# One-hot matrices of the row table with the assignments innermost, in pairs

**Trace summary.** The page is one execution under the profiler, slowest core; times in us unless marked ns, Lnnn a source line. Parts: engine busy times, 40 slices in busy tenths (PEclk is TensorE's granted clock), DMA queues, the critical chain, the costliest instruction groups (busy, mean ns, idle before and its releaser), DMA issues.

```text
span 790.7 us, 21195 instructions
## 1 busy us (share of the span) xinstructions
PE 645.2 (82%) x7600; PEld 558.5 (71%) x7601; DVE 494.3 (63%) x1027; ACT 333.3 (42%) x944; POOL 371.5 (47%) x258
## 2 busy tenths in 40 slices
PE   1414668999999999759999997129999999999984
PEld 1314657998999998237888885018999999999931
DVE  6897897554554454157898988973545544554514
ACT  2977976444444444013232323026444444444400
POOL 0004166888888885210101000022888888888520
PEclk9755898999999999978999997558999999999996
DMA  9995722465666443810000003003444444444383
GB/s 300 374 373 173 222 41 50 99 126 113 133 119 120 93 74 41 233 53 2 2 0 0 0 2 107 1 27 121 67 73 73 70 71 71 74 71 73 48 222 123
DMA packets 72583, 79.79 MB, mean 101 GB/s; under 512 B 6304, under 2 KB 64928, under 8 KB 72160
## 3 DMA queue, kind: packets, MB, share of 16 engines
q0 software_dynamic: 22656, 30.95, 24.0%
q1 hardware_dynamic: 49888, 48.35, 18.7%
HBM read 48.08 MB, written 31.20 MB: 100 GB/s over the span
## 4 chain that ended last, share of the span: by engine, by line
PE 59%; DVE 16%; issue 8%; DMA 7%; ACT 5%; SPq 3%; ACTq 1%; DVEq 1%; POOLq 0%; POOL 0%
PE PS L819 55%; DMA expert_sums<-A,place 3%; PE PS L876 3%; ACT A L719 2%; DMA A<-expert_sums 2%; DVE W L1234 2%; DVE A L1386 2%; DMA W<-w 1%; SPq L452 1%; DVE A L1586 1%; DVE A L1383 1%; ACT A L601 1%; DVE A L1445 1%; DVE A L1297 1%; SPq L454 1%
## 5 line engine op out<-in xcount | busy, mean ns | idle before, releaser
L819 PE MATMUL PS<-A,W 128*128 128x128 f16 (+1 forms) x3796 | 249.2, 228 | 16.5 <-DVE W L1234 11.9
L819 PEld LDWEIGHTS PS<-A,W 128*128 (+1 forms) x3796 | 240.8, 107 | 23.4 <-DVE W L1234 12.8
L529 POOL DMA_INDIRECT A<-xn_rows,token x118 | 162.5, 1377 | 184.0 <-DVE token L1409 124.1
L819 PE MATMUL PS<-W,A 128*128 (+1 forms) x1898 | 237.9, 281 | 5.6 <-issue 3.0
L547 POOL DMA_INDIRECT expert_sums<-A,place x118 | 195.9, 1660 | 73.9 <-issue 40.0
L719 ACT ACTIVATE A<-PS,b1s 128x128 f32<-128x128 f32 x600 | 161.6, 391 | 158.2 <-PE PS L819 155.3
L819 PEld LDWEIGHTS PS<-W,A 128*128 128x128 f16 (+1 forms) x1898 | 191.9, 104 | 32.8 <-issue 5.8
L1445 DVE CAST A<-A 128x1280 f16<-128x1280 f32 x58 | 51.8, 893 | 191.2 <-ACT A L719 191.2
L819 PE MATMUL PS<-A 32*128 32x128 f32 (+3 forms) x1248 | 66.4, 284 | 31.6 <-DVE A L1386 24.8
L1447 DVE TENSOR_TENSOR A<-A 128x1280 f16<-128x1280 f32 x58 | 86.6, 1493 | 2.0
L819 PEld LDWEIGHTS PS<-A 32*128 32x128 f32 (+3 forms) x1248 | 52.5, 152 | 43.3 <-DVE A L1386 29.8
(11 more groups left out here) (162 smaller groups left out, 424.0 us busy)
## 6 DMA issues: line engine op xcount, KB each, us to landing
W<-w SPq DMA_DIRECT2D x24, 640.0 KB, 11.2
A<-expert_sums SPq DMA_DIRECT2D x16, 512.0 KB, 7.5
expert_sums<-zeros SPq DMA_DIRECT2D x2, 2304.0 KB, 18.7
expert_sums<-zeros SPq DMA_DIRECT2D x12, 384.0 KB
xn_rows<-A SPq DMA_DIRECT2D x8, 512.0 KB, 7.0
A<-b SPq DMA_DIRECT2D x2, 1536.0 KB, 7.6
X<-x SPq DMA_DIRECT2D x4, 512.0 KB, 6.1
out<-X SPq DMA_DIRECT2D x8, 256.0 KB, 2.5
```

The costliest lines, as they stand in the source:

```text
L529: nc.gpsimd.indirect_dma_start(XG[q][:, u * D:(u + 1) * D], None, xn_dram[:, :], bass.IndirectOffsetOnAxis(ap=token[:, at:at + 1], axis=0) ...
L819: return nc.tensor.matmul(out_, l, r, start=start, stop=stop_, skip_group_check=True)
```

**Timings so far.**

- median of 3 runs: 794.55 us (792.15 to 795.28)
- span of the profiled execution (the page gives no other time for it): 790.7 us
- TensorE busy (PE): 645.2 us, 82%
- VectorE busy (DVE): 494.3 us, 63%
- ScalarE busy (ACT): 333.3 us, 42%
- chain that ended last, by engine: PE 59%, DVE 16%, issue 8%, DMA 7%, ACT 5%
- of it, line 1386 and line 1383 (the comparisons): 1% and 1%

**Computes.**

```python
x = x + 0.5 * ffn(layernorm(x))      # call 0
x = x + attn(layernorm(x))           # linear attention, 16 heads, chunks of 128
x = x + 0.5 * ffn(layernorm(x))      # call 1

def ffn(x):                          # E = 12 experts, K = 3 per token, I = 640
    probs = softmax(x @ Wr + br)
    top_vals, top_idx = top_k(probs, K)
    ew = softmax(top_vals)
    for e in range(E):
        sel = top_idx == e
        w_e = sum(where(sel, ew, 0)) / max(sel.sum(), 1)
        h = relu(x @ w1[e] + b1[e]) @ w2[e] + b2[e]
        out += sel.any(-1) * w_e * h
    phi = sigmoid(relu(mean(out) @ Wp1 + bp1) @ Wp2 + bp2)
    return out * (1 - 0.8 * (phi > 0.7))
```

**Patch.** The three one-hot buffers get the assignment as the innermost index inside a group of 12. The counter is stored twice side by side (`iota_2`), and the comparison is written over pairs of assignments: in the output, the counter and the key the innermost pair has step 1. ScalarE reads and writes runs of 3 elements in every 12, and TensorE reads both operands of its 48 products with a step of 12 elements. The number of instructions is the same.

```diff
-        iota_h = sb("iota_h", [P, P], F16)
+        iota_2 = sb("iota_2", [P, P, 2], F16)
...
-        OHB = carve(ASSIGN * NT, F16, at=0).rearrange("p (a n) -> p a n", a=ASSIGN)
+        OHB = carve(ASSIGN * NT, F16, at=0).rearrange("p (g n a) -> p g n a", a=GROUP, n=NT)
...
-        OHA = carve(ASSIGN * P, F16, at=xn_at).rearrange("p (a n) -> p a n", a=ASSIGN)
-        OHR = [carve(GROUP * NT, F16).rearrange("p (a n) -> p a n", a=GROUP) for _ in range(2)]
+        OHA = carve(ASSIGN * P, F16, at=xn_at).rearrange("p (g n a) -> p g n a", a=GROUP, n=P)
+        OHR = [carve(GROUP * NT, F16).rearrange("p (n a) -> p n a", a=GROUP) for _ in range(2)]
...
-                        ins = nc.scalar.activation(OHB[:, at * K:(at + 1) * K, :], OHR[g % 2][:, i * K:(i + 1) * K, :],
+                        cols = slice(i * K, (i + 1) * K)
+                        ins = nc.scalar.activation(OHB[:, g, :, cols], OHR[g % 2][:, :, cols],
                                                    ACT.Identity, scale=const("token1")[:, at:at + 1])
...
-                        ins = matmul(bank[3][:, 0:NT], OHA[:, a, :], OHB[:, a, :], a == 0, a == ASSIGN - 1)
+                        ins = matmul(bank[3][:, 0:NT], OHA[:, g, :, a - GROUP * g], OHB[:, g, :, a - GROUP * g], a == 0, a == ASSIGN - 1)
...
-                v.tensor_copy(iota_h[:, :], const("iota_p"))
+                v.tensor_copy(iota_2[:, :, :], const("iota_p").unsqueeze(2).to_broadcast([P, P, 2]))
...
+                def marks(into, n, key):
+
+                    twos = [P, n, GROUP // 2, 2]
+                    return v.tensor_tensor(into.rearrange("p n (h s) -> p n h s", s=2),
+                                           iota_2[:, 0:n, :].unsqueeze(2).to_broadcast(twos),
+                                           key.rearrange("p (h s) -> p h s", s=2).unsqueeze(1).to_broadcast(twos),
+                                           ALU.is_equal)
+
                 for g in range(ASSIGN // GROUP):
                     pairs = slice(g * GROUP, (g + 1) * GROUP)
                     if g >= 2:
                         dve.wait_ge(marked, 4 * f + g - 1)
-                    v.tensor_tensor(OHR[g % 2], iota_h[:, 0:NT].unsqueeze(1).to_broadcast([P, GROUP, NT]),
-                                    DB[:, pairs].unsqueeze(2).to_broadcast([P, GROUP, NT]),
-                                    ALU.is_equal).then_inc(raw_ready, 1)
-                    v.tensor_tensor(OHA[:, pairs, :], iota_h[:, :].unsqueeze(1).to_broadcast([P, GROUP, P]),
-                                    DM[:, pairs].unsqueeze(2).to_broadcast([P, GROUP, P]),
-                                    ALU.is_equal).then_inc(onehot_ready, 1)
+                    marks(OHR[g % 2], NT, DB[:, pairs]).then_inc(raw_ready, 1)
+                    marks(OHA[:, g], P, DM[:, pairs]).then_inc(onehot_ready, 1)
```

**Outcome.**

| | before | after |
|---|---|---|
| median of 9 runs | 792.77 us (788.84 to 795.28) | 787.64 us (784.99 to 790.58) |
| span of the profiled execution, and its time after | 790.7 us | 787.1 us, 788.94 us |

What follows compares the result with a forecast made beforehand. VectorE and the chain behind it were taken to set the time until the table of rows is found. Sum: 794.5 - 4.4 (second call) - 1.0 (first call) = 789.1 us, range 786.3 to 792.8.

Steps and rivals of the forecast that it cites:

- The doubled rate, four pairs of comparisons in 5.2 us: Second FFN call, VectorE: 16-bit operands with step 1 halve a comparison's streaming; a pair goes from 2.48 to about 1.3 us.
- VectorE itself would read the table of the second call, and TensorE's and ScalarE's step of 12 elements would take back some tenths; gain 4.4 us: Second call: VectorE could read the table at 519.75 instead of 524.41 us; about 4.7 us, less some tenths for step-12 reads.
- ScalarE is nearly full in the first call, so its later conversions hardly move; gain 1 us: First call: ScalarE also squares weights, 1.25 us per group, and with the markings is nearly full; 1 us counted there.
- Behind both, TensorE bounds the blocks and keeps the gain: After the table reads of both calls: TensorE sets the time of the blocks, so the gain stays in the total.
- The way to the other side, products of 286 ns: Step-12 reads slow each of TensorE's 48 multiplies to 286 ns, a 32-bit one's cost; time 800 us; slower given 0.05.

**Why the prediction was right, and which steps missed.**

In each of the two calls VectorE makes eight comparisons, ScalarE marks their results, and TensorE sums 48 products of them into the table of rows, which VectorE then reads. The main cause of the gain is the rate of the comparisons. With all three operands at 16 bits and step 1 a comparison of 1536 elements takes 0.95 us instead of 1.75, one of 708 takes 0.52 instead of 0.89, and the delay from the first comparison to the read of the table, summed over both calls, fell from 25.78 to 20.41 us. With the same new layout and only the counter spread with step 0 they took 1.75 and 0.89 us again, the delay was 25.78 us again, and the kernel took 792.7 us against 794.2 for the kernel before, a ratio of 0.9987 whose interval holds 1. With the old layout and the key stored twice, so that step 1 came from the other operand, the comparisons were fast, the delay was 18.79 us, and the kernel took 786.8 us against the same 794.2.

The forecast was a gain of 5.4 us and 789.1 us. The gain in the traces, summed over the two reads of the table, was 5.37 us, by the medians 5.1 us and by the ratio 5.7 us (4.2 to 7.2). The 1.5 us between 789.1 and the measured 787.64 come from the base: the forecast was made from a median of 794.55 us of three runs, which nine runs put at 792.77, 1.8 us lower. That the sum came so close is luck in part: two misses, 0.7 us too much in the second call and 0.6 us too little in the first, cancel.

- **The doubled rate, four pairs of comparisons in 5.2 us.** Right: 5.32 us in the second call. The operations behind them, which the forecast calls three, are five; its 2.2 us for them is right.
- **VectorE itself would read the table of the second call, and TensorE's and ScalarE's step of 12 elements would take back some tenths; gain 4.4 us.** The gain was 3.73 us. VectorE was ready 7.48 us after the first comparison, where 7.4 were forecast, and then waited 0.87 us for TensorE. The step that failed is the price of the reads with step 12, TensorE's above all: they were put at 0.3 us, and the last twelve products at their old 0.78 us; twelve take 1.5 us with step 12, and the 48 products became a gapless run of 5.91 us that ended last. The price is that of the moving operand. With that matrix alone put back to step 1, twelve products took 0.9 us; with the weights alone put back, 1.44. With both at step 1 and the fast comparison kept, VectorE was again the last, and the table was read 7.43 instead of 8.35 us after the first comparison. That kernel gave ScalarE its old steps too, so it does not part the two engines. An estimate from the trace does: after the change the last marking ended 6.65 us after the first comparison, and with 0.14 us of hand-over and products at their old 0.78 us TensorE would have been done at about 7.6, some 0.1 us behind VectorE. So nearly all of the wait is TensorE's.
- **ScalarE is nearly full in the first call, so its later conversions hardly move; gain 1 us.** ScalarE's first conversion of weights did stay where it was (it began at 57.87 against 57.78 us). The gain was 1.63 us all the same. The step that failed is to put the next stage on ScalarE: the low parts of the weights, on VectorE, come behind the read of the table, started 1.63 us earlier, and the chain that ended last kept that: TensorE's steady blocks began in it at 128.24 instead of 129.90 us. With the new layout and slow comparisons they began at 129.82 us.
- **Behind both, TensorE bounds the blocks and keeps the gain.** Right within what the runs resolve: over seven kernels, three of them with one run each, whose delays to the table lie between 18.8 and 33.4 us, the time moved with the delay about one to one. A single pair of traces is too coarse for it: the rest of the kernel differed between traces by about 2 us.
- **The way to the other side, products of 286 ns.** It did not come: a product cost 123 ns, twice as much and not four and a half times. Even so the slower group was harmless as long as the comparisons were slow: with the new layout and slow comparisons the products took the same 1.5 us a group, and the table was read 12.07 us after the first comparison, against 12.08 before the change.

What stays open: why the steps cost what they cost on TensorE and ScalarE. On TensorE only the steps 1, 2 and 12 were run, and of the moving operand only 1 and 12. Step 1 in every operand and the form in pairs always came together, so no run parts them. The 1.6 us by which the old layout with a doubled key reads its tables sooner than the changed kernel are seen in the traces and not in the time.

**What to carry to other kernels.**

When a comparison spreads one operand over another, look at the innermost step of every operand: storing either the counter or the key twice side by side gives all of them step 1 over pairs, and here that halved the time per element, from 1.04 to 0.52 ns. Choose the side whose doubling leaves the layout that the next engines read; doubling the key here kept TensorE's twelve products at 0.76 us, where the new layout made them 1.5. And price a layout at every engine that reads or writes it, since the stage that the change relieves can hand the end to the next one: here VectorE, relieved of 4.6 us, waited 0.87 us for TensorE.

**What the runs showed of the hardware that was not expected.**

For these products, TensorE's price for a step of 12 lies mostly in the moving operand. Products with 59 moving columns of 16 bits took 63 ns at step 1 (0.76 us for twelve), 120 ns with the moving operand at step 12 and the weights at step 1 (1.44), and 77 ns with the weights at step 12 and the moving operand at step 1 (0.92). The Trainium skill, page "SBUF — State Buffer", section "Door 1: The DMA port swizzle (why `[64,N]` ≈ `[32,N]`)", says that SBUF is read in lines of 16 bytes and that full bandwidth needs two or more hits in a line. The moving operand at a step of 24 bytes agrees, at 1.9 times; the weights at the same 24 bytes paid much less, 0.82 against 0.63 us for twelve loads. No run here steps the moving operand so that two elements fall in one line.

The time of these products did not follow the granted clock. With the weights alone at step 1, the 48 products took 5.77 us in the first call at a granted clock of 1.00 (2.4 GHz) and 5.75 us in the second at 0.50 (1.2 GHz). With both operands at step 1 (the old layout with the key doubled) they took 3.03 us in each call, again at 1.00 and at 0.50.

ScalarE pays for a step as well: four markings of 177 elements took 1.43 us with step 1 on both sides, 1.63 with runs of three elements on both sides, and 3.43 when the output went element by element with a step of 59. With that write the kernel took 800.1 us where the kernel before took 791.8, one run each.
